# New orders of ScalarE and VectorE in the prologue of an attention and FFN kernel, and the weight casts issued at other times

## The chip, the cores and the metric

The kernel runs on the 8 cores of one Trainium2 chip. Each core computes one of the 8 sequences, with all the weights, and exchanges nothing with the others. The metric is the device time of the slowest core in microseconds.

## The reference, cut to what matters

One layer, x of shape (8, 2048, 2048) in f32, 16 heads of 128:

```
x = x + attn(layernorm(x))
x = x + ffn(layernorm(x))

attn: q = rmsnorm(x @ wq)                     per head; the first 64 of 128 columns get rope
      latent = x @ w_kv_down                  2048 -> 512
      v = latent @ wv
      k = rmsnorm(concat(rope(latent @ w_k_rope), latent @ w_k_nope))
      out = softmax(causal(q k^T / sqrt(128))) v @ wo
ffn:  h = x @ W1^T                            2048 -> 8192
      a = gelu(0.1 * clip(round(h / 0.1), -32768, 32767))
      out = a @ W2^T                          8192 -> 2048
```

## The kernel before, in words

Every product runs in bf16 with f32 sums. A block is 128 rows of the sequence; there are 16. A group is 4 heads; there are 4. Five engine programs are written out by hand, each in its own order, and meet only at semaphores.

**Prologue, slots -15 to -1.** For block k SyncE loads x (`load_x`, L531, 1 MB a load, 4 buffers up to block 11 and then 2). VectorE takes mean and variance (`stats`, L764), GpSimd the power -1/2 (`ln_pow`, L631), VectorE the shift (`shift`, L776), ScalarE writes the normalised bf16 block (`apply`, L1057). TensorE transposes it in two halves into banks 0 and 1 (`ln_t`, L1150); ScalarE copies the first half to `lb` (`first_half`, L1086, line L1088), VectorE the second (`ln_copy`, L783, line L785). The load of block k waits until `apply` of the block that held its buffer is done; SyncE also waits for the last piece of `wkv` ahead of block 4, for the second piece of `wqa` ahead of block 5 and for its fourth and last ahead of block 6.

Slot -15 holds blocks 0 to 3: the latent product (L1181), in four pieces of the weight `wkv`, and then the Q product (L1188), in four pieces of `wqa`, with `ln_t(4)` ahead of the last piece. Slot s from -14 to -3 holds the latent and Q products of block s + 18 and K and V products (L1209, L1215) of earlier blocks, with `ln_t` of the next block behind the first product. Slots -2 and -1 hold the last K and V products.

**Norm and rope of Q and K blocks.** Every Q and K product goes through ScalarE (square L1079 into the single buffer `sqf`, and bf16 copy L1083, in `evac`, L1064), VectorE (`reduce_rope`, L817: the sum of squares L821, and rope where the block is VectorE's), GpSimd (`root`, L664, line L667, the power -1/2), and then `norm` on VectorE (L842, lines L846 and L848) or `key_norm` on GpSimd (L669, line L675). TensorE then transposes it (`trans`, L1240) into bank 7, which all of these share: the next transpose waits until VectorE has copied the last one out (`t_out`, L860, lines L869 and L873). The order is that of the list `TSEQ`. `RED`, `NORM` and `T_AT` say which block is reduced, normalised and copied out in which slot; `RED_LATE` are the Q blocks 0 to 3. Their copies out are due in slots -14 and -13.

**Attention, slots 0 to 293.** In each slot TensorE computes scores, transposes, a piece of a projection (Q, K and V of the next group, later Wo) and weighs V; ScalarE takes the exponential. VectorE's order in a slot is: averages out, mask, V copies or Wo additions, copies out of bank 7 (`t_out`), Wo statistics, `norm`, `reduce_rope`. Wo and the second layer norm go through the blocks from the last to the first: five of the 16 within slots 236 to 293, the other eleven (i = 5 to 15 in the loops) behind the slots. Then comes the FFN.

**Casts.** W1 and W2 come as f32. GpSimd's DMAs (`cast`, L611, line L615) write them once as bf16 to memory of the chip, 128 transfers that each read 1 MB and write 0.5 MB. `CAST` says in which slot each is issued: before, 20 in slots -13 to -4, 73 in slots 1 to 193, 8 from slot 222; the 27 left over (`CAST_LEFT`) are issued in the FFN, each behind a wait for the FFN's progress. GpSimd issues them between its own instructions; its DMAs and SyncE's x loads run on the core's 16 DMA engines. The FFN reads the cast weights by 512 loads through a ring of 13 buffers.

Of the kernel before, what the change touches and what calls it, by code (L numbers as in the profile page):

```python
# [225 lines left out]
ON_DVE = [PROJ[e][0] == "Q" or (PROJ[e][1] == 0 and PROJ[e][2] in (10, 12, 14)) for e in NT]  # L226
# [36 lines left out]
T_AT = {}  # L263
# [13 lines left out]

CAST = {}
_k = 0
for _s in range(-13, -3):  # L280
    for _ in range(2):
        CAST.setdefault(_s, []).append(_k)
        _k += 1
for _s in range(1, 270):
    if (_s % 8 in (1, 4, 6) and _s < 194) or (_s >= 222 and _s % 6 == 0):
        CAST.setdefault(_s, []).append(_k)
        _k += 1
NCAST = _k
# [47 lines left out]
def build_nc():  # L336
# [111 lines left out]
    with contextlib.ExitStack() as stk:  # L448
# [158 lines left out]
        def gpsimd_prog(g):  # L607
# [23 lines left out]
            def ln_pow(k):  # L631
                g.wait_ge(s_st, k + 1)
                if k >= 2:
                    g.wait_ge(s_ln, k - 1)
                g.tensor_tensor(rr[k % 2], ve[k % 2], half[:, 0:1], OP.pow).then_inc(s_rr, 1)
# [28 lines left out]
            def root(m):  # L664
                g.wait_ge(s_tk, m + 1)
                g.wait_ge(s_red, m + 1)
                g.tensor_tensor(rs[m % 4], se[m % 4], half, OP.pow).then_inc(s_rs, 1)  # L667
# [12 lines left out]
            g.memset(qwc[0:32, :], 1.0).then_inc(s_cst, 1)  # L680
            g.wait_ge(s_bnd, 1)
            g.tensor_tensor(brt, bnd, posh, OP.pow).then_inc(s_brt, 1)
            ln_pow(4)
            ln_pow(5)
            for m in RED_LATE[:2]:
                root(m)
            ln_pow(6)
            for m in RED_LATE[2:]:
                root(m)
            for s in range(-14, END):  # L690
                c = s - P0
# [38 lines left out]
                        ln2_pow(g, i)  # L730
            for i in range(NLN, 16):
                ln2_pow(g, i)
            for j, k in enumerate(CAST_LEFT):
                g.wait_ge(s_w, 2 + 3 * j)
                cast(k)

# [6 lines left out]
        def vector_prog(v):  # L743
# [20 lines left out]
            def stats(k):  # L764
                v.wait_ge(d_xa[xs_of(k)], 16 * XCOUNT[k])
                for j in range(4):
                    v.bn_stats(bn[k % 2][:, j, :], xa[xs_of(k)][:, 512 * j:512 * j + 512])
                v.drain()
                v.bn_aggr(mv[k % 2], bn[k % 2])
                v.drain()  # L770
                if k >= 2:
                    v.wait_ge(s_rr, k - 1)
                v.tensor_scalar(ve[k % 2], mv[k % 2][:, 1:2], 1e-5, None, OP.add
                                ).then_inc(s_st, 1)

            def shift(k):  # L776
                v.wait_ge(s_rr, k + 1)
                if k >= 2:
                    v.wait_ge(s_ln, k - 1)
                v.scalar_tensor_tensor(nm[k % 2], mv[k % 2][:, 0:1], -1.0, rr[k % 2],  # L780
                                       OP.mult, OP.mult).then_inc(s_nm, 1)

            def ln_copy(k):  # L783
                v.wait_ge(s_lT, 2 * k + 2)
                v.tensor_copy(view(lb, k * 2048 + 1024, [[1, 1024]]), bankh[1]  # L785
                              ).then_inc(s_lEb, 1)
# [55 lines left out]
            def norm(m):  # L842
                b = tok[m % 4]
                v.wait_ge(s_rs, m + 1)
                v.drain()
                v.tensor_tensor(b[:, :, 0:32], view(rt1, 0, [[32, 4], [1, 32]]),  # L846
                                view(rs[m % 4], 0, [[1, 4], [0, 32]]), OP.mult)
                v.tensor_tensor(b[:, :, 32:128], b[:, :, 32:128],  # L848
                                view(rs[m % 4], 0, [[1, 4], [0, 96]]), OP.mult
                                ).then_inc(s_nv, 1)  # L850
# [92 lines left out]
            exp_bias()  # L943
            stats(4)
            shift(4)
            ln_copy(4)
            stats(5)
            shift(5)
            v.wait_ge(s_cst, 3)
            for m in RED_LATE[:2]:  # L950
                reduce_rope(m)
                norm(m)
            ln_copy(5)
            stats(6)
            for m in RED_LATE[2:]:
                reduce_rope(m)
                norm(m)
            for s in range(-14, 0):
                c = s - P0
                if c + 2 < 16:  # L960
                    shift(c + 2)
                for m in RED.get(s, []):
                    reduce_rope(m)
                    if ON_DVE[m]:
                        norm(m)
                if 5 < c + 1 < 16:
                    ln_copy(c + 1)
                evs = T_AT.get(s, [])
                for kind, a, b in evs[:1]:
                    t_out(kind, a, b)  # L970
                if c + 3 < 16:
                    stats(c + 3)
                for kind, a, b in evs[1:]:
                    t_out(kind, a, b)

            for n in range(0, END):
                a = n - 2
                if 0 <= a - 1 < NSLOT and 2 * a - 1 in ENDS:
                    av_out(ENDS[2 * a - 1])
                if 0 <= a < NSLOT and 2 * a in ENDS and kind_of(a) == "B":  # L980
                    av_out(ENDS[2 * a])
                if 1 <= n <= NSLOT:
                    mask(n - 1)
                for e in ENDED.get(n - 1, []):
                    if PROJ[e][0] == "V" and PROJ[e][3] >= 0:
                        v_copy(e)
                    if PROJ[e][0] == "W":
                        wo_add(PROJ[e][2], bank[BANK[e]], (s_pj, e + 1))
                for kind, x, y in T_AT.get(n, []):
                    t_out(kind, x, y)  # L990
                for e in ENDED.get(n - 1, []):
                    if PROJ[e][0] == "W":
                        wo_stats(PROJ[e][2])
                for m in NORM.get(n, []):
                    if ON_DVE[m]:
                        norm(m)
                for m in RED.get(n, []):
                    reduce_rope(m)
                if n in NM_AT:
                    shift2(NM_AT[n])  # L1000
                if 0 <= a < NSLOT and 2 * a in ENDS and kind_of(a) == "C":
                    av_out(ENDS[2 * a])
# [49 lines left out]
        def scalar_prog(s):  # L1052
# [36 lines left out]
                             ).then_inc(s_lEa, 1)  # L1089

            apply(0)
            for k in range(4):
                apply(k + 1)
                first_half(k)
            for e in ENDED[-15][:4]:
                evac(e)
            first_half(4)
            apply(5)
            for e in ENDED[-15][4:]:
# [49 lines left out]
        def tensor_prog(t):  # L1149
# [178 lines left out]
                    if p == 3:  # L1328
                        mm.then_inc(s_pj, 1)
            for p in range(4):  # L1330
                if p == 3:
                    ln_t(4)
                t.wait_ge(d_q0[p], 16)
                for c in range(4):
                    e = EIDX["Q", 0, c]
                    if p == 0:
                        bank_free(e)
                    for dc in range(4 * p, 4 * p + 4):
                        mm = q_mm(e, dc)
                    if p == 3:  # L1340
                        mm.then_inc(s_pj, 1)
# [175 lines left out]
```

## Time and profile before

| | |
|---|---|
| median of 3 runs | 2861.91 us (2860.28 to 2862.26) |
| the profiled execution's own time | 2866.64 us |
| its span (slowest core, core 4) | 2865.1 us; the eight cores 2851.1 to 2865.1 |
| TensorE, matmuls | busy 2739.6 us (96%) |
| TensorE, weight loads | busy 1420.8 us (50%) |
| VectorE | busy 953.9 us (33%) |
| ScalarE | busy 698.9 us (24%) |
| GpSimd | busy 409.0 us (14%) |
| VectorE L869, `t_out` of Q, 48 to qT | mean 480 ns |
| VectorE L785, `ln_copy`, 16 | mean 691 ns |
| casts, issue to landing | median 7.2 us (w1b), 8.8 us (w2b) |
| x loads, issue to landing | median 12.0 us |

The busy time of TensorE is modelled from starts, since matmuls overlap; what tells is the idle time before an instruction and what ended it. Times are counted from the first instruction of the core. The slots -14, -12, -6 and -5 begin with their latent products at 82.55, 119.45, 184.65 and 208.18 us, slot 0 with the first scores at 256.89, the FFN at 1092.70.

### The profile page before, as it was taken

How to read it: one execution, taken by the hardware profiler on the slowest of the kernel's cores; microseconds unless marked ns; L12 is line 12 of the kernel's file. 1: busy time of each engine (PE TensorE's matmuls, PEld its weight loads, DVE VectorE, ACT ScalarE, POOL GpSimd, SP SyncE). 2: the span in 40 equal slices, each digit the busy share in tenths (PEclk: the TensorE clock that was granted, in tenths of full speed). 3: DMA queues.
4: the chain of work that ended last, by engine and by line, in shares of the span. 5: the costliest groups of instructions: out<-in, count | busy, mean ns of one | idle time of the engine just before them, and what ended most of it. 6: DMA issues, size and time to landing. Idle time of an engine off the chain costs nothing.

```text
span 2865.1 us, 46135 instructions; the slowest of 8 cores (2851.1 to 2865.1 us)
## 1 busy us (share of the span) xinstructions
PE 2739.6 (96%) x16384; PEld 1420.8 (50%) x16384; DVE 953.9 (33%) x2217; ACT 698.9 (24%) x885; POOL 409.0 (14%) x711
## 2 busy tenths in 40 slices
PE   4888999999899999999999999999999999999999
PEld 3555656656566444444444444444444444444444
DVE  3655575665635444331002331001332001332000
ACT  2445666666564111110000111000111000111000
POOL 1345464554600000000000000000000000000000
PEclk8999999999999999999999999999999999999999
DMA  9497755675942447999755445565445655445562
GB/s 208 90 133 111 105 90 97 93 115 90 141 118 81 169 156 187 239 201 209 237 184 166 151 154 173 190 196 169 154 149 167 198 183 179 153 155 168 179 197 89
DMA packets 114619, 445.63 MB, mean 156 GB/s; under 512 B 13792, under 2 KB 20192, under 8 KB 106208
## 3 DMA queue, kind: packets, MB, share of 16 engines
q1 hardware_dynamic: 90432, 335.72, 36.8%
q0 software_dynamic: 14752, 90.19, 21.9%
q10 hardware_dynamic: 9216, 16.78, 1.6%
q8 instruction: 141, 2.31, 0.3%
q14 instruction: 78, 0.64, 0.1%
HBM read 499.25 MB, written 100.66 MB: 209 GB/s over the span
## 4 chain that ended last, share of the span: by engine, by line
PE 88%; POOL 3%; DVE 2%; issue 2%; DMA 2%; DVEq 1%; ACT 1%; POOLq 0%; ACTq 0%; SPq 0%
PE b L1445 15%; PE sp L1445 15%; PE b L1417 15%; PE sp L1417 15%; PE b L1188 6%; PE sp L1397 5%; PE b L1312 3%; PE sp L1283 3%; PE b L1225 2%; POOL rs L667 1%; DMA xa<-x 1%; PE b L1181 1%; PE b L1240 1%; PE b L1215 1%; DVEq L822 1%
## 5 line engine op out<-in xcount | busy, mean ns | idle before, releaser
L1129 ACT ACTIVATE act<-t 128x512 bf16<-128x512 f32 x256 | 161.3, 630 | 1382.0 <-DVE t L1032 1382.0
L1445 PE MATMUL b<-wr,act 128*128 128x512 bf16 x2048 | 443.3, 379 | 0.0
L1445 PE MATMUL sp<-wr,act 128*128 128x512 bf16 x2048 | 443.3, 379 | 0.0
L1417 PE MATMUL sp<-ln2T,wr 128*128 128x512 bf16 x2048 | 442.5, 379 | 0.0
L1417 PE MATMUL b<-ln2T,wr 128*128 128x512 bf16 x2048 | 442.4, 379 | 0.0
L1116 ACT ACTIVATE pt<-sp,nb 128x1024 bf16<-128x1024 f32 (+2 forms) x288 | 306.6, 1068 | 219.2 <-PE sp L1283 202.4
L1445 PEld LDWEIGHTS b<-wr,act 128*128 128x128 bf16 x2048 | 200.4, 98 | 241.6
L1445 PEld LDWEIGHTS sp<-wr,act 128*128 128x128 bf16 x2048 | 200.4, 98 | 241.6
L1417 PEld LDWEIGHTS b<-ln2T,wr 128*128 128x128 bf16 x2048 | 200.4, 98 | 241.6
L1417 PEld LDWEIGHTS sp<-ln2T,wr 128*128 128x128 bf16 x2048 | 200.3, 98 | 241.4
L1312 PEld LDWEIGHTS b<-vt,pt 128*128 128x128 bf16 x2176 | 147.2, 98 | 76.1 <-issue 18.4
L1312 PE MATMUL b<-vt,pt 128*128 128x129 bf16 x2176 | 174.0, 221 | 11.4 <-DVE avt L897 11.2
L1027 DVE TENSOR_SCALAR t<-b 128x512 f32<-128x512 f32 x128 | 88.5, 692 | 278.4 <-PE b L1417 278.4
L1027 DVE TENSOR_SCALAR t<-sp 128x512 f32<-128x512 f32 x128 | 88.5, 692 | 275.9 <-PE sp L1417 275.9
L667 POOL TENSOR_TENSOR rs<-se,half 128x4 f32<-128x4 f32 x128 | 140.4, 1097 | 245.2 <-DVE se L823 245.2
L1049 DVE TENSOR_TENSOR xr<-sp,xr 128x512 f32<-128x512 f32 x32 | 22.1, 692 | 418.8 <-PE sp L1445 418.8
L1049 DVE TENSOR_TENSOR xr<-b,xr 128x512 f32<-128x512 f32 x32 | 22.1, 692 | 418.8 <-PE b L1445 418.8
L1188 PE MATMUL b<-wqa,lb 128*128 128x512 bf16 x640 | 157.6, 382 | 3.6 <-DVE vt L857 3.5
L1032 DVE TENSOR_SCALAR t<-t 128x512 f32<-128x512 f32 x256 | 109.3, 427 | 42.8 <-issue 42.6
L1283 PE MATMUL sp<-qT,kT 128*128 128x256 bf16 x768 | 120.7, 274 | 2.6 <-issue 2.6
L1240 PE MATMUL b<-ident,tok 128*128 128x128 bf16 x512 | 51.2, 224 | 46.8 <-DVE tok L848 22.6
L821 DVE TENSOR_REDUCE ss<-sqf 128x4 f32<-128x512 f32 x128 | 86.7, 678 | 22.7 <-ACT sqf L1079 22.3
(154 smaller groups left out, 2303.7 us busy)
## 6 DMA issues: line engine op xcount, KB each, us to landing
wr<-w1b SPq DMA_DIRECT2D x256, 512.0 KB, 3.3
wr<-w2b SPq DMA_DIRECT2D x256, 512.0 KB, 4.1
w1b<-w1p POOLq DMA_DIRECT2D x64, 512.0 KB, 7.2
w2b<-w2p POOLq DMA_DIRECT2D x64, 512.0 KB, 8.8
xa<-x SPq DMA_DIRECT2D x16, 1024.0 KB, 12.0
xd<-x SPq DMA_DIRECT2D x16, 1024.0 KB, 5.5
x2s<-xd SPq DMA_DIRECT2D x16, 1024.0 KB, 3.8
xr<-x2s SPq DMA_DIRECT2D x64, 256.0 KB, 4.9
```

The lines of the kernel that those rows point to most:

```text
L667: g.tensor_tensor(rs[m % 4], se[m % 4], half, OP.pow).then_inc(s_rs, 1)
L821: v.tensor_reduce(ss[m % 4], sqf, axis=AX, op=OP.add).then_inc(s_sq, 1)
L1027: v.tensor_scalar(t1[k % 2], bank[4 * (tb % 2) + fc % 4], M32, -M32, OP.add, OP.add).then_inc(s_f1a, 1)
L1032: v.tensor_scalar(t2[k % 2], t1[k % 2], 32767.0, -32768.0, OP.min, OP.max).then_inc(s_f1b, 1)
L1116: s.activation(pt[n % 3][:, lo:hi], pair[n % 2][:, lo:hi], AF.Exp, bias=nb, scale=ROOT_DK).then_inc(s_exp, 1)
L1129: s.activation(act[:, fc, :], t2[fc % 2], AF.Gelu_apprx_tanh, scale=0.1).then_inc(s_gel, 1)
L1188: return t.matmul(bank[BANK[e]], lb[:, tc, dc, :], (wqb if g == 1 else wqa)[:, dc, :], start=(dc == 0), stop=(dc == 15))
L1283: mm = t.matmul(o[:, p * 256:p * 256 + 256], key, q_block(4 * g + hh, 2 * qq, 2), start=True, stop=True)
L1312: mm = t.matmul(bank[4][:, qc * 129:qc * 129 + 129], pt[n % 3][:, at:at + 128], vt[:, kt, hh, :], start=(first and qc == qcs[0]), stop=(fi ...
L1397: mm = t.matmul(bank[wi % 4], q_block(h, c, 1), wo_of(dq, h), start=(h == 0), stop=(h == 15))
L1417: mm = t.matmul(bank[4 * (tb % 2) + fc % 4], wt[:, dc * 128:(dc + 1) * 128], ln2T[:, dc, (3 - tb) * 512:(4 - tb) * 512], start=(dc == 0), ...
L1445: return t.matmul(bank[b0 + tcl], act[:, fc, tcl * 128:(tcl + 1) * 128], wt[:, fs * 512:(fs + 1) * 512], start=(fc == 0), stop=(fc == 63))
```

## The change

ScalarE copies the first half of block 3 ahead of `apply(4)`, and evacuates the four latent products ahead of it. TensorE does `ln_t(4)` one piece earlier. GpSimd does `ln_pow` 4 to 6 ahead of the roots of the four late Q blocks. VectorE's slots up to -14 are written out anew, its order within slots -13 to -1 changes where no statistics are left, and in attention `norm` goes ahead of `t_out`. The casts are 2 in slots -6 and -5, 81 in slots 1 to 193 (five in twelve), 23 from slot 222 to 288 (one in three), 5 beside the Wo of i = 5 to 9, and 17 in the FFN.

```diff
-for _s in range(-13, -3):
-    for _ in range(2):
+for _s in (-6, -5):
+    for _ in range(1):
         CAST.setdefault(_s, []).append(_k)
         _k += 1
-for _s in range(1, 270):
-    if (_s % 8 in (1, 4, 6) and _s < 194) or (_s >= 222 and _s % 6 == 0):
+for _s in range(1, 290):
+    if (_s % 12 in (1, 3, 6, 8, 10) and _s < 194) or (_s >= 222 and _s % 3 == 0):
...
 gpsimd_prog
-            ln_pow(4)
-            ln_pow(5)
-            for m in RED_LATE[:2]:
-                root(m)
-            ln_pow(6)
-            for m in RED_LATE[2:]:
+            for k in range(4, 7):
+                ln_pow(k)
+            for m in RED_LATE:
                 root(m)
...
             for i in range(NLN, 16):
                 ln2_pow(g, i)
-            for j, k in enumerate(CAST_LEFT):
+                if 5 <= i <= 9:
+                    cast(NCAST + i - 5)
+            for j, k in enumerate(CAST_LEFT[5:]):
...
 vector_prog
             stats(4)
             shift(4)
-            ln_copy(4)
             stats(5)
             shift(5)
+            ln_copy(4)
+            stats(6)
             v.wait_ge(s_cst, 3)
-            for m in RED_LATE[:2]:
-                reduce_rope(m)
-                norm(m)
-            ln_copy(5)
-            stats(6)
-            for m in RED_LATE[2:]:
-                reduce_rope(m)
-                norm(m)
-            for s in range(-14, 0):
+            for j in range(4):
+                if j == 2:
+                    ln_copy(5)
+                    t_out(*T_AT[-14][0])
+                if j == 3:
+                    shift(6)
+                    t_out(*T_AT[-14][1])
+                reduce_rope(RED_LATE[j])
+                norm(RED_LATE[j])
+            stats(7)
+            for s in range(-13, 0):
                 c = s - P0
                 if c + 2 < 16:
                     shift(c + 2)
-                for m in RED.get(s, []):
+                evs = T_AT.get(s, [])
+                red = RED.get(s, [])
+                late = c + 3 >= 16
+                for m in red[:1]:
                     reduce_rope(m)
                     if ON_DVE[m]:
                         norm(m)
-                if 5 < c + 1 < 16:
+                if not late:
+                    for m in red[1:]:
+                        reduce_rope(m)
+                        if ON_DVE[m]:
+                            norm(m)
+                if c + 1 < 16:
                     ln_copy(c + 1)
-                evs = T_AT.get(s, [])
                 for kind, a, b in evs[:1]:
                     t_out(kind, a, b)
-                if c + 3 < 16:
+                if late:
+                    for m in red[1:]:
+                        reduce_rope(m)
+                        if ON_DVE[m]:
+                            norm(m)
+                else:
                     stats(c + 3)
                 for kind, a, b in evs[1:]:
                     t_out(kind, a, b)
...
 attention, in each slot n: these three lines from behind wo_stats to ahead of t_out
+                for m in NORM.get(n, []):
+                    if ON_DVE[m]:
+                        norm(m)
                 for kind, x, y in T_AT.get(n, []):
                     t_out(kind, x, y)
...
 scalar_prog
             apply(0)
-            for k in range(4):
+            for k in range(3):
                 apply(k + 1)
                 first_half(k)
+            first_half(3)
             for e in ENDED[-15][:4]:
                 evac(e)
+            apply(4)
             first_half(4)
             apply(5)
...
 tensor_prog, the four pieces of the Q product of slot -15
             for p in range(4):
-                if p == 3:
+                if p == 2:
                     ln_t(4)
```

## Rows read from the trace of the kernel before

**Rows 1.** Span and granted clock of two cores (core: us, clock).

```profile
core 2: 2863.1 us, clock 0.990
...
core 4: 2865.1 us, clock 0.988
```

**Rows 2.** Stretches, core 4: us; PE, PEld, DVE, ACT, POOL busy; clock; DMA share; GB/s.

```profile
119.45:184.65 65.20, 62.35 (x673) 44.32 (x673) 44.75 (x114) 36.93 (x48) 37.87 (x63) 0.97 1.01 141
184.65:208.18 23.53, 12.40 (x113) 7.92 (x112) 12.13 (x30) 6.13 (x9) 8.12 (x14) 0.78 0.78 143
208.18:256.89 48.71, 40.93 (x374) 25.62 (x373) 30.04 (x78) 20.87 (x35) 30.88 (x49) 0.93 0.66 98
256.89:927.60 670.71, 625.60 (x5494) 412.68 (x5493) 398.46 (x1129) 410.79 (x486) 288.23 (x483) 0.99 0.62 103
...
1092.70:2865.10 1772.40, 1769.13 (x8209) 802.32 (x8207) 333.83 (x583) 164.66 (x258) 14.06 (x28) 1.00 0.60 178
```

**Rows 3.** TensorE in time order: start, us, what, [idle before, releaser].

```profile
30.32 3.62 PE L1181 MATMUL sp<-lb,wkv 128*128 128x128 bf16 x32
...
54.61 1.86 PE L1181 MATMUL b<-lb,wkv 128*128 128x128 bf16 x16 [19.63 <-ACT lb L1088]
...
67.84 1.03 PE L1188 MATMUL b<-wqa,lb 128*128 128x512 bf16 x4
...
90.52 3.62 PE L1188 MATMUL b<-wqa,lb 128*128 128x512 bf16 x16
103.75 0.58 PE L1240 MATMUL b<-ident,tok 128*128 128x128 bf16 x4 [9.61 <-DVE qT L869]
...
146.83 0.71 PE L1161 MATMUL sp<-ident,lna 128*128 128x128 bf16 x5 [2.85 <-issue]
...
200.41 0.58 PE L1240 MATMUL b<-ident,tok 128*128 128x128 bf16 x4 [11.13 <-DVE tok L848]
200.79 5.61 PE L1188 MATMUL sp<-wqa,lb 128*128 128x512 bf16 x16
...
251.81 0.58 PE L1240 MATMUL b<-ident,tok 128*128 128x128 bf16 x4 [4.93 <-DVE qT L869]
```

**Rows 4.** ScalarE in time order.

```profile
51.35 2.09 ACT L1061 ACTIVATE lna<-xa,nm,rr 128x2048 bf16<-128x2048 f32 x1 [22.84 <-DVE nm L780]
53.35 1.00 ACT L1088 ACTIVATE lb<-sp 128x1024 bf16<-128x1024 bf16 x1
```

**Rows 5.** The chain of waits: start, us, what.

```profile
171.86 20.55 DMA xa<-x
```

**Rows 6.** X loads issued at 53.7, and those at 86.5 and 105.4.

```profile
L532 SPq DMA_DIRECT2D xa<-x x1: 327/327/327, 53.7 to 53.7; - x1
...
DMA to landing us min/median/max: 10.0/10.0/10.0
...
L532 SPq DMA_DIRECT2D xa<-x x2: 328/328/328, 86.5 to 105.4; - x2
...
DMA to landing us min/median/max: 4.8/4.9/5.0
```

**Rows 7.** VectorE in time order.

```profile
86.98 0.69 DVE L821 TENSOR_REDUCE ss<-sqf 128x4 f32<-128x512 f32 x1 [2.83 <-ACT sqf L1079]
...
90.07 0.68 DVE L821 TENSOR_REDUCE ss<-sqf 128x4 f32<-128x512 f32 x1
...
93.75 2.46 DVE L767 BATCH_NORM_STATS2 bn<-xa 128x6 f32<-128x512 f32 x4
...
129.62 0.69 DVE L821 TENSOR_REDUCE ss<-sqf 128x4 f32<-128x512 f32 x1
...
133.25 0.67 DVE L821 TENSOR_REDUCE ss<-sqf 128x4 f32<-128x512 f32 x1
...
192.51 2.47 DVE L767 BATCH_NORM_STATS2 bn<-xa 128x6 f32<-128x512 f32 x4 [12.13 <-DMA xa<-x]
```

**Rows 8.** TensorE of core 2 in time order.

```profile
194.70 0.38 PE L1240 MATMUL b<-ident,tok 128*128 128x128 bf16 x4 [4.14 <-DVE tok L848]
```

More of the change, by code:

```diff
@@ L993, in vector_prog @@
                         wo_stats(PROJ[e][2])
-                for m in NORM.get(n, []):
-                    if ON_DVE[m]:
-                        norm(m)
                 for m in RED.get(n, []):
```

## The prediction

> **What bounds the kernel now.** I read the stretches of time first [rows 2]. In the FFN (1092.70 to 2865.10) TensorE is busy 1769.13 of 1772.40 us: nothing that the change does to other engines or to the DMA can shorten it, and the ten casts that leave it free nobody. The attention (256.89 to 927.60) is busy 625.60 of 670.71. The prologue is the loose part: TensorE works 12.40 of the 23.53 us of slot -6, and 40.93 of the 48.71 us of slots -5 to -1. So the end is set by the prologue's waits and by TensorE's work behind them, and a microsecond won in the prologue is won at the end, unless attention gives it back.
>
> Then TensorE's rows with an idle time before them [rows 3]. Each shows start, length, and in brackets the wait and its releaser. The big ones are 19.63 us ahead of the second part of the latent product (54.61, released by ScalarE's copy L1088), 9.61 at 103.75 (VectorE's copy out of the shared transpose bank), 2.85 at 146.83 that no semaphore explains ("issue"), 11.13 at 200.41, and 4.93 at 251.81. The rows of ScalarE [rows 4] explain the first: the copy for x block 3 starts at 53.35 because apply(4) stands ahead of it in the queue and waited 22.84 us. Block 3 itself had been transposed long ago. The chain of waits [rows 5] explains the 11.13: an x load that is issued at 171.86 and needs 20.55 us. Last the landings [rows 6]: two x loads ahead of the first cast take 4.8 and 5.0 us. The slow one lies among two casts per slot, at a DMA share of 1.01 [rows 2].
>
> **Part 1, ScalarE's first order.** first_half(3) no longer stands behind apply(4). Its transpose is done when the latent product starts (30.32), the copy takes 1.0 us [rows 4] and is ready by about 31, ahead of the fourth block's turn at 34.98. The whole 19.63 goes. The part behind it took 54.61 to 67.84, 13.2 us [rows 3]; some of it runs at half clock after the wait, so between 11.6 and 13.2: new end 46.6 to 48.2, say 47.5. The Q product of four blocks with ln_t(4) took 67.84 to 82.55, 14.7 us. Late is next ln_t(4), now ahead of piece 2: it needs apply(4), 51.35 + 2.09 = 53.4, unchanged because x block 4's load is unchanged. Pieces 0 and 1 (6.9 us) end at 54.4, so it doesn't wait. The last piece of wqa has landed by 53.7, since SyncE waits for it ahead of the x load issued then [rows 6]; in time. Slot -14 starts at 62.2 in place of 82.55.
>
> **Part 2, VectorE's order up to slot -13.** Here VectorE is late, not TensorE. stats(6) now stands ahead of the first reduce_rope, and x block 6 lands at 53.7 + 10.0 = 63.7 [rows 6]. Prices [rows 7]: a Q block's reduce, rope and norm 90.07 - 86.98 = 3.1 us alone and 3.6 beside GpSimd's ropes; the norm statistics 2.46 for their four passes and 0.6 behind them, 3.1; a K block's reduce 0.67 and its addition, 1.0; an ln_copy 0.69 and a t_out 0.48 (table of the profile), 0.1 less each where they follow without a wait. In order: stats(6) to 66.9; block 0 to 70.0, where TensorE (at 66.7 after L4 and ln_t(5)) has waited 3 to 4 us; block 1, ln_copy(5), t_out to 74.1; block 2, t_out, block 3 to 80.8; stats(7) to 83.9; shift waits for GpSimd, 85.0; m4 to 88.6; K reduce, ln_copy(6), t_out to 90.5, where TensorE waits again 4 to 5 us; stats(8) to 93.6 and a t_out, another 2 us. TensorE then has one transpose and one product left: slot -12 starts at about 95.5. Before it was 119.45. The gain is 24 us, and the 9.61 us wait is gone because t_out follows its block directly. I take 2 us off for half clock after these waits: 22. From slot -12 on TensorE needs 10.1 us a slot (64 latent and 16 Q products, 4 + 4 for K and V, 16 + 8 transposes, at the pitch of the undisturbed slots: the reduce of slot -11 starts at 129.62, 10.1 behind 119.45 [rows 2, 7]) and VectorE some 9.5 (3.6 + 1.0 + 0.6 + 0.9 + 3.1 and the wait for GpSimd), so TensorE leads again.
>
> **Part 3, the casts.** 18 of 20 leave the prologue and the remaining two are issued in slots -6 and -5, behind the last x load. With loads of 5 us in place of 20.55, block 14 lands 5 us behind its issue at 171.86 [rows 5], some 3 us ahead of the point at which VectorE began to wait for it, 192.51 - 12.13 = 180.4 [rows 7]. Slot -6 falls from 23.53 to 10.1: gain 13.4. Slots -12 to -7 took 65.20 [rows 2] where 6 x 10.1 = 60.5; the difference is the 2.85 at 146.83 and the slow clock behind it. I take its cause to be code that arrives late on full DMA engines, and 4.6 of gain; if it stays, zero.
> The casts go to attention (81 for 73 in slots 1 to 193, and 23 for 8 from slot 222) and five beside Wo. Attention has a DMA share of 0.62 [rows 2]; TensorE's waits there name the other engines and "issue", never a transfer, and what it needs by DMA is loaded tens of us ahead. That cover hides them. GpSimd spends some 0.55 us on an issue, and is busy 288 of 671 us: 8 more issues in 194 slots, nothing. If the cover fails see the third rival; I take 2 us for it.
>
> **Part 4, the order in the last slots.** Slots -5 to -1 took 48.71 [rows 2]. With ln_copy and the first t_out ahead of the K blocks, slot -2's first t_out comes at about 3 us instead of 8: the 4.93 wait becomes some 3.3 (it now ends with GpSimd's norm of that K), and slots -2 and -1 need 10.0 for the 13.8 us from 243.1 to 256.89. Slot -4 loses about 0.5, since its K reduce now waits behind ln_copy, and slot -3 gains 0.5. Together 3.9; bounds 0 and 7 (all three waits gone).
> In attention norm now stands ahead of t_out. Only 6 slots below 222 have both, each worth at most a t_out of 0.5: zero, bounds -2 and +2.
>
> **The sum.** Core 4, the slowest: 22 + 4.6 + 13.4 + 3.9 - 2 = 42. On core 2 the same places lose 4.14 us, not 11.13, before slot -6's transposes [rows 8], so it gains 7 to 8 less there and some 35 in all; it starts at 2863.1 for 2865.1 [rows 1]. Without the late load the cores differ mainly by their waits in attention, so the slowest may be one like core 2, a span of 2863 - 35 = 2828, or one like core 4, 2865 - 42 = 2823; I take 2825. The profiled execution took 2866.64 for a span of 2865.1, 1.5 more, and 4.7 more than the median of 2861.91. The forecast is 2825 + 1.5 - 4.7 = 2822, a gain of 40. Bounds from the parts: least 16 for parts 1 and 2, should the half clock take 8 instead of 2, + 13.4 + 0 + 0 - 6 = 23 (2839); most 24 + 4.6 + 13.4 + 7 + 2 = 51 (2811).
>
> **Rivals.**
> 1. The start is given back: VectorE's queue, not the copy, has always set slot -12, and my count of it is short. For it: VectorE is the releaser at 103.75. Against: that wait arose because t_out stood behind four blocks and two statistics. It would leave parts 3 and 4, 22 us minus 2: 2842.
> 2. The clock. TensorE falls to 1.2 GHz after waits: the Q product at 200.79, behind 11.13 us of idle time, needs 5.61 us where the one at 90.52 needs 3.62 [rows 3]. The new order has three waits of 2 to 5 us close together. If slots -14 to -12 ran at half clock throughout, they would lose some 6 beside VectorE's chain and 10 in slot -12: 2822 + 16 = 2838. Against: the one at 90.52 kept its speed, though TensorE had just waited for block 0's norm (86.98 + 3.1) [rows 7]. The Trainium skill's TensorE: Matmul & The Clock Gate, HAM oscillation, speaks of a kernel whose work between waits never got warm; by that rule this rival holds.
> 3. Slower than before. The casts now lie beside attention, where TensorE runs through its code fastest (5494 matmuls in 671 us), and each late piece of code costs what slots -12 to -7 lost to one, 65.2 - 60.5 = 4.7 us with its slow clock. It decides from nine more such stalls, 9 x 4.7 = 42; 12 of them give 2822 + 56 = 2878. For it: the wait at 146.83 came while the DMA was full. Against: eight more casts move the share of 0.62 by about 0.03.
> 4. The x loads stay slow because the eight cores read the same memory at once: half of part 3's 13.4 is lost, 2829. Against: the two loads of 4.8 and 5.0 us were made by all cores at once too.
>
> **How the numbers follow.** The forecast has 0.80, rival 1 0.05, rival 2 0.06, rival 3 0.03, rival 4 0.06. The range 2811 to 2838 holds the forecast's bounds, rival 4 and just rival 2. Faster by over 0.2% (5.7 us, about what a measurement can tell) in all but rival 3 and a sliver beside it: 0.96; within 0.2% 0.01; slower 0.03.
>
> **What would show it.** In the profile after: no wait of TensorE on ScalarE's L1088 copy; slot -12's latent product at 95 to 97 and slot -6 of 10 us; x loads of about 5 us from block 9 on; the first scores at 211 to 215; attention of 667 to 675; an FFN of 1772. Wrong would be: "issue" waits in attention beyond 10 us on the slowest core, an x load over 10 us behind block 9, or a granted clock under 0.8 between 60 and 110.

## The result, and the profile after

The changed kernel takes 2834.98 us (median of 4 runs), the kernel before 2862.09 us beside it: a ratio of 0.9903, 95% interval 0.9883 to 0.9922, so 27 us faster. The forecast was 2822 with a range of 2811 to 2838. The direction held, the time lies in the range, and the point is 13 us too low. One of the four executions, at 3149.59 us, was disturbed: such executions are part of no ratio given here, but the medians count them, and without it this one would be 2833.17. The profiled execution took 2833.17 us, for a span of 2831.6.

The first lines show the cores (columns as in [rows 1]), the next ones the stretches of core 2, the slowest, cut at the same events as in [rows 2] (that of 95.50 to 157.40, for example, holds the slots -12 to -7). Slot -14 begins at 62.4, slot -12 at 95.5, slot -6 at 157.4, slot -5 at 167.5, slot 0 at 218.8, the end of attention is 893.8, and the FFN begins at 1059.2.

```profile
core 2: 2831.6 us, clock 0.994
core 3: 2824.2 us, clock 0.996
core 4: 2827.4 us, clock 0.995
```

```profile
62.40:95.50 33.10, 23.68 (x232) 15.51 (x233) 24.98 (x69) 13.66 (x19) 11.20 (x15) 0.89 0.42 140
95.50:157.40 61.90, 61.58 (x669) 44.90 (x674) 48.33 (x123) 36.93 (x48) 33.04 (x54) 0.98 0.16 55
157.40:167.50 10.10, 10.05 (x113) 7.27 (x113) 7.99 (x21) 6.16 (x8) 5.98 (x10) 1.00 0.25 95
167.50:218.80 51.30, 41.00 (x370) 25.44 (x373) 30.67 (x79) 20.85 (x35) 28.04 (x45) 0.93 0.39 63
218.80:893.80 675.00, 619.46 (x5397) 412.15 (x5489) 396.69 (x1129) 410.72 (x486) 301.65 (x508) 0.99 0.82 120
893.80:1059.20 165.40, 164.50 (x883) 80.45 (x901) 82.01 (x146) 23.03 (x11) 8.66 (x16) 1.00 0.53 172
1059.20:2831.60 1772.40, 1760.53 (x8045) 802.36 (x8207) 334.00 (x583) 164.47 (x258) 9.52 (x18) 1.00 0.58 175
```

Slot -6 needs 10.10 us in place of 23.53, and slots -12 to -7 need 61.90 in place of 65.20 [rows 2]. The DMA share of this stretch has fallen from 1.01 to 0.16. The next row is the one that doesn't fit: slots -5 to -1 need 51.30 us, where they needed 48.71 before and 44.8 were predicted. The DMA share of attention rose from 0.62 to 0.82, a rise of 0.20 where the prediction had argued with some 0.03.

TensorE in time order shows why (columns as in [rows 3]); first up to slot -12, then from slot -5 on:

```profile
45.98 0.81 PE L1204 MATMUL b<-wqa,lb 128*128 128x512 bf16 x3
...
51.81 1.03 PE L1204 MATMUL b<-wqa,lb 128*128 128x512 bf16 x4
54.56 0.61 PE L1171 MATMUL sp<-ident,lna 128*128 128x128 bf16 x8 [1.72 <-ACT lna L1075]
...
62.35 3.74 PE L1197 MATMUL b<-lb,wkv 128*128 128x128 bf16 x64
...
69.03 0.38 PE L1256 MATMUL b<-ident,tok 128*128 128x128 bf16 x4 [2.04 <-DVE tok L847]
...
74.41 1.03 PE L1231 MATMUL sp<-wv,latT 128*128 128x512 bf16 x4
76.38 3.73 PE L1197 MATMUL b<-lb,wkv 128*128 128x128 bf16 x64 [0.95 <-ACT lb L1102]
...
89.51 0.58 PE L1256 MATMUL b<-ident,tok 128*128 128x128 bf16 x4 [4.83 <-DVE qT L868]
...
92.95 0.58 PE L1256 MATMUL b<-ident,tok 128*128 128x128 bf16 x4 [1.16 <-DVE qT L868]
93.33 1.91 PE L1231 MATMUL sp<-wv,latT 128*128 128x512 bf16 x4
...
176.84 0.38 PE L1256 MATMUL b<-ident,tok 128*128 128x128 bf16 x4 [1.06 <-POOL tok L675]
...
189.28 0.38 PE L1256 MATMUL b<-ident,tok 128*128 128x128 bf16 x4 [1.18 <-POOL tok L675]
...
202.22 0.38 PE L1256 MATMUL b<-ident,tok 128*128 128x128 bf16 x4 [0.81 <-POOL tok L675]
...
206.72 1.03 PE L1225 MATMUL b<-wk,latT 128*128 128x512 bf16 x4
...
213.82 0.59 PE L1256 MATMUL b<-ident,tok 128*128 128x128 bf16 x4 [3.28 <-POOL tok L675]
```

The 19.63 and the 9.61 us of [rows 3] are gone. In the last slots almost every slot now has a wait on GpSimd's `tok`, the K block that `key_norm` writes. The row at 206.72 is the first of slot -2.

The table gives where the main points lie, as means over the eight cores (us from the start of each core), and attention with Wo as the length from slot 0 to the FFN.

| | before | predicted | after |
|---|---|---|---|
| slot -14 | 82.7 | 62.2 | 61.8 |
| slot -12 | 119.1 | 95.5 | 95.5 |
| slot -5 | 202.2 | | 167.0 |
| slot 0 | 252.5 | 211 to 215 | 218.0 |
| slot 0 to FFN | 834.1 | | 837.8 |
| FFN to the end | 1772.4 | 1772 | 1772.4 to 1773.1 |

### The profile page after: what moved, and what is told of

Read it like the earlier page. It is cut to its first block, busy times and chain, and to the rows that moved or that the text cites. A ratio compares the mean times of both kernels' runs of the same rounds, so it can differ in the third digit from the quotient of the medians.

```text
span 2831.6 us, 45836 instructions; the slowest of 8 cores (2824.2 to 2831.6 us)
## 1 busy us (share of the span) xinstructions
PE 2719.0 (96%) x16095; PEld 1417.9 (50%) x16384; DVE 952.8 (34%) x2217; ACT 698.5 (25%) x885; POOL 409.6 (14%) x711
## 4 chain that ended last, share of the span: by engine, by line
PE 88%; POOL 3%; issue 3%; DVE 2%; DMA 2%; DVEq 1%; ACT 1%; POOLq 0%; SPq 0%; ACTq 0%
PE b L1461 16%; PE sp L1461 16%; PE b L1433 16%; PE sp L1433 16%; PE b L1204 6%; PE sp L1413 5%; PE b L1328 3%; PE sp L1299 3%; PE b L1241 2%; POOL rs L667 2%; DMA wqa<-wqp 1%; PE b L1231 1%; PE b L1256 1%; DVEq L821 1%; PE b L1225 1%
## 5 line engine op out<-in xcount | busy, mean ns | idle before, releaser
L1328 PE MATMUL b<-vt,pt 128*128 128x129 bf16 x2176 | 174.0, 221 | 12.1 <-DVE avt L896 11.0
L1204 PE MATMUL b<-wqa,lb 128*128 128x512 bf16 x599 | 151.2, 384 | 4.0 <-DVE vt L856 1.8
L1413 PE MATMUL sp<-lb,qT 128*128 128x512 bf16 x385 | 89.3, 379 | 0.6
```

Source lines behind the costliest of these rows:

```text
L1204: return t.matmul(bank[BANK[e]], lb[:, tc, dc, :], (wqb if g == 1 else wqa)[:, dc, :], start=(dc == 0), stop=(dc == 15))
L1328: mm = t.matmul(bank[4][:, qc * 129:qc * 129 + 129], pt[n % 3][:, at:at + 128], vt[:, kt, hh, :], start=(first and qc == qcs[0]), stop=(fi ...
L1413: mm = t.matmul(bank[wi % 4], q_block(h, c, 1), wo_of(dq, h), start=(h == 0), stop=(h == 15))
```

## The experiments

Each kernel was compared with the kernel before on the same chip. "After" is the changed kernel.

**The start undone** (`start_old`): after, with the old orders of ScalarE, GpSimd, VectorE and TensorE up to slot -14.

```diff
-            for k in range(3):
+            for k in range(4):
                 apply(k + 1)
                 first_half(k)
-            first_half(3)
             for e in ENDED[-15][:4]:
                 evac(e)
-            apply(4)
             first_half(4)
...
+            for s in range(-14, 0):
```

> The changed kernel with ScalarE's, GpSimd's, VectorE's and TensorE's order of before up to slot -14; casts, late slots and attention as changed. Theory: slot -12 starts at 119 us again in place of 96, all 23 us of it reach the end, less what the half clock of slot -12 (11.2 for 10.1 us) gives back: 2856 to 2858. Rival (part of the start is given back later anyway): under 2850.

Ratio to before 0.9968 (0.9954 to 0.9983); its profiled execution took 2855.46 us, just under what was expected, with a span of 2853.9. Slot -12 is back at 117.4 to 119.8, slot 0 at 238.4 to 242.6. Core 4 of it, TensorE in time order:

```profile
53.41 1.87 PE L1195 MATMUL b<-lb,wkv 128*128 128x128 bf16 x16 [19.64 <-ACT lb L1102]
...
103.78 0.58 PE L1254 MATMUL b<-ident,tok 128*128 128x128 bf16 x4 [8.05 <-DVE qT L871]
```

Both waits of [rows 3] are back, and slot 0 starts 23 us later on average than in after (241.0 for 218.0). So parts 1 and 2 together are worth what was predicted, up to slot 0; of the 23 us some 20 are left in the mean of the eight spans.

**ScalarE's first order alone** (`fh3_only`): before, with this edit only.

```diff
-            for k in range(4):
+            for k in range(3):
                 apply(k + 1)
                 first_half(k)
+            first_half(3)
             for e in ENDED[-15][:4]:
                 evac(e)
+            apply(4)
             first_half(4)
```

> The kernel before with only ScalarE's first order changed (first_half(3) ahead of the evacuations, apply(4) behind them). Theory: the 19.63 us wait goes by this edit, but VectorE's old queue takes part of it back: TensorE's next wait is on VectorE's blocks, so slot -14 starts at 63 to 65 (82.5 before) and slot -12 between 100 and 112 (118 to 120 before, 95 to 96 after). The late x load of slot -6 stays, so the time is 2842 to 2855. Rival (VectorE's queue alone has set slot -12): slot -12 stays at 116 to 119 and the time within 3 us of before.

It took 2845.93 us, ratio 0.9925 (0.9903 to 0.9946). Slot -14 starts at 59.7 to 61.3 and slot -12 at 97.5 on average: both earlier than expected. TensorE of core 2:

```profile
69.06 0.58 PE L1242 MATMUL b<-ident,tok 128*128 128x128 bf16 x4 [2.60 <-DVE tok L848]
69.86 5.88 PE L1190 MATMUL b<-wqa,lb 128*128 128x512 bf16 x15 [0.22 <-issue]
82.51 0.58 PE L1242 MATMUL b<-ident,tok 128*128 128x128 bf16 x4 [6.77 <-DVE qT L869]
```

One moved copy on ScalarE brings slot -12 from 119.1 to 97.5, that is 21.6 of the 23.6 us. VectorE's whole new order, with the small edits of GpSimd and TensorE, brings the other 2.0, and 1.1 of them are left at slot -11 (107.6 here, 106.5 in after), since after's slot -12 has a longer tail of half clock. The old order waits 2.60 + 6.77 us here, the new one 2.04 + 0.34 + 0.95 + 4.83 + 1.16: the sums are the same, 9.4 and 9.3 us, with one long wait exchanged for several short ones. The new order of VectorE without ScalarE's copy was not run.

**The casts, undone and alone** (`cast_old`: after with the old schedule; `casts_only`: before with the new one, the edit shown).

```diff
-for _s in range(-13, -3):
-    for _ in range(2):
+for _s in (-6, -5):
+    for _ in range(1):
...
-for _s in range(1, 270):
-    if (_s % 8 in (1, 4, 6) and _s < 194) or (_s >= 222 and _s % 6 == 0):
+for _s in range(1, 290):
+    if (_s % 12 in (1, 3, 6, 8, 10) and _s < 194) or (_s >= 222 and _s % 3 == 0):
...
```

> The changed kernel with the casts issued as before (20 in slots -13 to -4, 73 in attention, 8 from slot 222, 27 in the FFN). Theory: the casts' share of the gain is the late x load and the code stall of the prologue, 13 to 18 us on the cores that had both, and attention gives 2.9 us back by code that arrives late (mean 'issue' 6.95 us after, 4.10 before). So 2846 to 2850 for 2835; slot -6 of 15 to 24 us again on most cores; 'issue' in attention back to some 4 us. Rival (the x loads were slow because VectorE was late, not because of the casts): slot -6 stays at 10.1 us and the time at 2835.

> The kernel before with only the new cast schedule. Theory: the slots -12 to -6 take 10.1 us each from the second on, no x load is late, slot 0 starts at 237 to 243 (248 to 257 before), attention takes 3 us longer by TensorE's issue waits (7 us a core in place of 4), and the time is 2846 to 2852. Rival (the stalls of the prologue are of the kernel's order, not of the casts): one wait of over 5 us is left between slots -10 and -5, and the time is over 2857.

`cast_old` took 2849.37 us, ratio 0.9945 (0.9928 to 0.9963). Its slot 0 starts at 228.5 to 235.0, and on every core slot -6 or slot -5 takes 16 to 24 us again. For `casts_only` there is the profiled execution's 2855.08 us and no ratio. All its slots from -11 to -6 take 10.1 us, its slot 0 starts at 238.2 on average against 252.5, and attention with Wo takes 835.9 us. The stalls of the prologue come with the casts in both kernels, and moving the casts is worth 14 us up to slot 0 whichever order VectorE has. Its 2855 is above the 2846 to 2852 that I expected: its slowest core needed 841.8 us for attention with Wo.

**VectorE's old order in slots -5 to -1** (`late_old`).

```diff
-                if not late:
-                    for m in red[1:]:
-                        reduce_rope(m)
...
+                for m in red[1:]:
+                    reduce_rope(m)
...
-                if late:
-                    for m in red[1:]:
-                        reduce_rope(m)
```

> The changed kernel with VectorE's old order in slots -5 to -1 (all reduces and norms ahead of ln_copy and the first copy out). Theory: the new order is a loss of its own, because GpSimd's K norm now waits behind ln_copy: slots -5 to -1 take 48.7 us or a little less with it undone, for 51.3; the time falls by 2.5 us to 2832. My prediction of it: 45 us with the new order and 49 with the old, so 4 us slower with it undone, 2839.

It took 2837.04 us, ratio 0.9900 (0.9880 to 0.9919), the same as after within the intervals. But slot 0 starts at 215.2 on average against 218.0: in its own stretch the old order is 2.8 us better, where I had said in part 4 that the new one would gain 3.9. Attention with Wo took 840.6 us for 837.8, which hides it in the total. Why it was longer no run shows; TensorE's waits without a releaser make up 1.2 us of it.

**A third order of the same stretch** (`late_new`): the K block that GpSimd waits for is reduced ahead of `ln_copy`; only VectorE's own K block stays behind the first `t_out`.

```diff
-                if not late:
-                    for m in red[1:]:
+                if True:
+                    for m in red[1:2] if late else red[1:]:
...
                 if late:
-                    for m in red[1:]:
+                    for m in red[2:]:
```

> The kernel after, but in slots -5 to -1 the K block that feeds GpSimd is reduced ahead of ln_copy; only VectorE's own K block stands behind the first t_out. Theory (part 4 failed because the K reduce that GpSimd waits for was put behind ln_copy): the waits of TensorE on GpSimd's tok in that stretch fall from 5 to 7 us to under 3, slots -5 to -1 take 45 to 47 us in place of 51.3, slot 0 starts at 212 to 215, and the time is 2829 to 2832 if attention keeps its length. Rival (GpSimd's own work is what is late): the stretch stays at 50 to 52 and the time at 2834 to 2836. Second rival (attention gives it back in waits without a releaser, as it seemed to in the kernel with the old late order): slot 0 at 212 to 215 and the time still 2833 to 2837.

It took 2830.34 us, ratio 0.9882 (0.9857 to 0.9906). Slots -5 to -1 take 43.9 us on average, less than expected, and slot 0 starts at 211.9. Core 2, TensorE:

```profile
177.69 0.39 PE L1256 MATMUL b<-ident,tok 128*128 128x128 bf16 x4
...
188.65 0.39 PE L1256 MATMUL b<-ident,tok 128*128 128x128 bf16 x4
...
199.36 0.39 PE L1256 MATMUL b<-ident,tok 128*128 128x128 bf16 x4
...
208.78 0.38 PE L1256 MATMUL b<-ident,tok 128*128 128x128 bf16 x4 [2.17 <-POOL tok L675]
```

These are the same four transposes that waited 1.06, 1.18, 0.81 and 3.28 us on `tok` in after. Three wait no more, and the fourth waits 2.17. The rival, that GpSimd's own work is what is late, is out for the first three. Of 6.1 us won up to slot 0, 4.4 are left in the mean of the eight spans; attention with Wo took 839.5 on average, so the second rival holds for 1.7 us. The time alone doesn't tell this kernel from after, since the two intervals overlap.

**Norm behind `t_out` in attention, as before** (`attn_old`).

```diff
-                for m in NORM.get(n, []):
-                    if ON_DVE[m]:
-                        norm(m)
                 for kind, x, y in T_AT.get(n, []):
                     t_out(kind, x, y)
...
+                for m in NORM.get(n, []):
+                    if ON_DVE[m]:
+                        norm(m)
```

> The changed kernel with norm behind t_out in attention, as before. Theory: TensorE's waits there on the copies out of the transpose bank fall from a mean of 2.6 to 0.4 us and those on norm rise from 6.6 to 7.6, the sum falls by about 1 us and the time by 1, to 2834. Rival (the casts alone made attention 3.4 us longer): no change in either kind of wait.

2833.99 us, ratio 0.9891 (0.9872 to 0.9911): not told apart from after. By TensorE's waits over 0.1 us in attention with Wo, summed per core and averaged over the cores, the new order saves 0.4 us on VectorE's `tok` (6.98 to 6.57) and loses 1.9 on `qT` (0.62 to 2.55). So by its waits the edit costs 1.5 us, inside the bounds of -2 and +2. The length, 836.5 against 837.8, agrees, but shows nothing by itself: it differs by up to 14 us between the cores of one kernel.

**Half of attention's casts** (`half_att`) **and a denser end of attention alone** (`dense_222`).

```diff
-    if (_s % 12 in (1, 3, 6, 8, 10) and _s < 194) or (_s >= 222 and _s % 3 == 0):
+    if (_s % 9 in (1, 5) and _s < 194) or (_s >= 222 and _s % 2 == 0):
...
-                if 5 <= i <= 9:
-                    cast(NCAST + i - 5)
+                if i >= 5:
+                    cast(NCAST + 2 * (i - 5))
+                    cast(NCAST + 2 * (i - 5) + 1)
```

> The kernel after with only the places of its casts changed: 43 in slots 1 to 193 (81 in after), 34 from slot 222 (23), 22 beside Wo's blocks 5 to 15 (5), 27 in the FFN (17). Theory (the casts in attention cost TensorE waits that no semaphore explains): issue waits in attention fall from 7 us a core to 3 or less, those that are left lie near casts, attention falls from 837.8 to about 833 to 834 up to the FFN, and the time is 2829 to 2832. Rival (the waits do not follow the casts): 6 to 8 us of issue waits a core stay and the time is 2834 to 2836, or more if the casts beside Wo slow that stretch.

```diff
-    if (_s % 12 in (1, 3, 6, 8, 10) and _s < 194) or (_s >= 222 and _s % 3 == 0):
+    if (_s % 11 in (1, 3, 6, 8) and _s < 194) or (_s >= 222 and _s % 2 == 0):
```

> The kernel after with 34 casts from slot 222 (23 in after) and 71 in slots 1 to 193 (81); 5 beside Wo as in after, 16 in the FFN. Theory (the cliff of half_att lies in the slots from 222, where the transfers xd and x2s of the second residual wait behind the casts): TensorE waits 15 to 45 us on ln2T, lb and xd, and the time is 2855 to 2885. Rival (the 22 casts beside Wo made it): waits on them under 6 us, 2834 to 2842.

`half_att` took 2926.45 us, ratio 1.0193 (1.0177 to 1.0209), 90 us more than either theory gave. `dense_222` took 2881.15 us (2 runs), ratio 1.0058 (1.0036 to 1.0080), and has the dense part from slot 222 alone. From slot 0 to the first Wo product behind the slots the two take 720.6 and 721.8 us on average, for 676.0 in after: that part of the loss, 45 us, comes with the dense casts from slot 222. `half_att` loses another 19 us beside Wo (180.9 for 161.8) and 11 in the FFN (1783.6 for 1772.6), which `dense_222` doesn't. Whether its 22 casts beside Wo do this or the late chain ahead of them, no run separates. TensorE of core 2 of `dense_222`, then stretches 780 to 900 of its chain of waits (start, length, what):

```profile
859.23 1.01 PE L1267 MATMUL b<-ident,lnd 128*128 128x128 bf16 x8 [30.79 <-DVE ln2T L887]
...
927.10 1.01 PE L1267 MATMUL b<-ident,lnd 128*128 128x128 bf16 x8 [17.55 <-DVE lb L881]
```

```profile
789.28 35.45 DMA x2s<-xd
824.80 32.72 DMA xd<-x
...
878.36 12.25 DMA x2s<-xd
890.68 34.90 DMA xd<-x
```

`xd` is the block of x that the residual of Wo needs, and `x2s` its store. They share the DMA engines with the casts. Times to landing of the three, five and five such transfers issued between 700 and 830 us on core 2, in before, in after and in `dense_222`:

```profile
DMA to landing us min/median/max: 10.7/29.4/33.4
```

```profile
DMA to landing us min/median/max: 10.8/13.7/45.5
```

```profile
DMA to landing us min/median/max: 32.7/35.4/58.3
```

These figures mix different transfers. The first two loads are issued together and are slow in each kernel (29.4 and 33.4 us in before, 34.0 and 45.5 in after). For the second of them VectorE waits in after, though TensorE doesn't:

```profile
  DVE xd L914: 5.0, 1
```

The first store and the load behind it tell more: 10.7 and 7.4 us in before with 8 casts from slot 222, 10.8 and 13.7 in after with 23, 35.4 and 32.7 in `dense_222` with 34. With a cast in every second slot in place of every third they are late, each behind the one before, and TensorE waits 48 us and then runs cold (granted clock 0.88 from 860 to 960).

The first 509 us of attention (slots 1 to 193 with all their casts, and some way beyond) answer the other question. The table has TensorE's "issue" waits over 0.1 us there, per core, and how long behind slot 0 the first scores start that read `lb`, some 515 us on; both are means over the eight cores.

| casts in the stretch | kernel | issue waits, us | waits over 1 us, all cores | first scores that read `lb`, us |
|---|---|---|---|---|
| 43 | `half_att` | 1.66 | 0 | 508.8 |
| 65 | `wo_more` | 3.20 | 5 | 509.2 |
| 71 | `combo2` | 3.26 | 6 | 512.4 |
| 71 | `dense_222` | 3.55 | 8 | 513.3 |
| 73 | `fh3_only` | 2.83 | 3 | 512.9 |
| 73 | before | 3.60 | 7 | 512.4 |
| 73 | `cast_old` | 4.01 | 8 | 515.2 |
| 81 | `start_old` | 3.79 | 10 | 513.3 |
| 81 | `attn_old` | 4.52 | 12 | 513.0 |
| 81 | after | 4.92 | 12 | 515.2 |
| 81 | `late_new` | 5.15 | 13 | 515.9 |
| 81 | `casts_only` | 5.34 | 14 | 513.9 |
| 81 | `late_old` | 5.40 | 16 | 515.9 |

The waits grow with the number of casts, with a scatter of 1 to 2 us between kernels that have the same number. `half_att` starts these scores 6.3 us earlier than after (508.8 for 515.2): an estimate of 0.17 us for each of 38 casts, of which the waits themselves are 3.3 us in all. It rests on this one pair; `wo_more`, with 22 casts more than `half_att`, is as early. The issue waits of `half_att` up to the FFN, 5.96 us, seemed to speak for the rival, until they were split by stretch: 1.66 where the casts are sparse and 3.57 in the 162 us where they are dense.

**The parts that held, put together** (`combo2`: `late_new`, `attn_old`, and ten casts moved from attention to the FFN; `wo_more`: six more moved to Wo).

```diff
-    if (_s % 12 in (1, 3, 6, 8, 10) and _s < 194) or (_s >= 222 and _s % 3 == 0):
+    if (_s % 11 in (1, 3, 6, 8) and _s < 194) or (_s >= 222 and _s % 3 == 0):
```

> late_new with attn_old's order in attention and a cast schedule of 71 in slots 1 to 193 (81 in after), 23 from slot 222, 5 beside Wo and 27 in the FFN (17 in after). From the runs so far: slot 0 at 212 (late_new), attention up to the FFN 837.8 - 1.3 (attn_old) - 1.4 (ten casts fewer at (332.1 - 326.7) / 38 = 0.14 us each) = 835, FFN 1772.4; so 2825 to 2829 in all. Rival (the gains of the parts aren't additive, attention gives them back): 2830 to 2833.

```diff
+    if (_s % 3 == 1 and _s < 194) or (_s >= 222 and _s % 3 == 0):
...
+                if i >= 5:
+                    cast(NCAST + i - 5)
```

> combo2 with 65 casts in slots 1 to 193, 23 from slot 222, 11 beside Wo's blocks 5 to 15 and 27 in the FFN. Theory (the stretch beside Wo has room; what broke half_att was the density from slot 222): the same or 1 us less than combo2, 2824 to 2829, no wait of TensorE on lb, ln2T or xd over 2 us. Rival (Wo's stretch itself has no room for more than the five): waits on ln2T or xd of 5 us or more, and 2835 or more.

`combo2` took 2823.92 us, ratio 0.9857 (0.9836 to 0.9878), slot 0 at 211.2, 834.9 us up to the FFN, and 1772.4 for the FFN with 27 casts. That is just below the 2825 to 2829 that I expected. It beats after by 11 us in the medians (the two intervals don't overlap), and before by 1.4%. `wo_more` took 2824.56 us, ratio 0.9859 (0.9841 to 0.9876), the same: 832.8 us up to the FFN on average, though its slowest core had 9.1 us of issue waits. Eleven casts beside Wo do no harm that shows; a higher density from slot 222 does. The slowest cores of `combo2`:

```profile
core 1: 2820.6 us, clock 0.995
...
core 3: 2821.4 us, clock 0.994
...
core 5: 2820.7 us, clock 0.995
```

## Why the prediction was right, and where it was not

**Parts 1 and 2: right in the sum, half right in the cause.** Slot -14 was predicted at 62.2 and starts at 62.4 and 61.7 on cores 2 and 4. This is in part luck, as two errors cancel: on core 2 the latent product ends at 45.98 where I had 47.5, and `ln_t(4)`, of which I had said that it doesn't wait, waits 1.72 us for `apply(4)`. The waits predicted between the slots -14 and -12 were 3 to 4, 4 to 5 and about 2 us; on core 2 they are 2.04, 4.83 and 1.16, with 0.34 and 0.95 that I had not listed. Slot -12 was predicted at 95.5 and starts at 95.5 and 96.3. The walk through VectorE's queue, instruction by instruction, gave this. Rival 1, that VectorE's queue has always set slot -12, is out. What it didn't give is the worth of the reordering: I wrote that the 9.61 us wait is gone because `t_out` follows its block directly. `fh3_only` shows that the wait shrinks to 6.77 in the old order as well, and that ScalarE's copy is 21.6 of the 23.6 us. I had walked the new queue only, and never the old queue with the earlier start.

Slot -12 took 11.0 to 11.5 us on these cores, so the half clock after the waits cost 0.9 to 1.4 of the 2 us that I had allowed. Rival 2, half clock throughout, is out: 0.89 was granted between 62.4 and 95.5, and the latent product of 76.38 needs 3.73 us like the one at 62.35, at full pitch. Its mechanism shows in pieces. On core 4 the first wait is longer, 3.51 us, and the Q product behind it needs 5.09 us where core 2, behind 2.04, needs 3.40; over the slots -14 and -13 the granted clock is 0.83 on core 4 and 0.91 on core 5. And on core 2 TensorE did fall to 1.2 GHz behind the 4.83 us of idle time: its 4 K products at 89.92 need 1.88 us and its 4 V products at 93.33 need 1.91, for 1.03 at 74.41. The Trainium skill, TensorE: Matmul & The Clock Gate, HAM oscillation, describes short pieces of work that start cold each time because of the waits between them. The trace agrees for the piece between the 4.83 and the 1.16 us, and not for the stretch as a whole.

**Part 3: right in the prologue.** All slots from -11 to -6 take 10.1 us on every core, no x load is late (5.5 to 6.6 us for those issued from 78.6 on, core 2), and the 2.85 us wait without a releaser is gone with the casts. Rival 4 is out. `cast_old` and `casts_only` show from both sides that the casts are the cause; that the 2.85 us were code that came late is not shown. In attention I had 2 us for the casts and nothing for norm's place. Undone one at a time they are worth 2.2 and 1.3 us (835.6 and 836.5 for 837.8), both together 3.7 (834.1 in before). The 2 us were near, but not by their reason: I had argued that the share of 0.62 would move by 0.03 and that this cover hides the casts. It went to 0.82. From slot 222 on 15 more casts were issued, which I had not weighed, and the eight were weighed too low as well: in the first 509 us of attention the share rose from 0.69 to 0.84 on core 4. The waits without a releaser grew from 4.10 to 6.95 us a core up to the FFN. On the slowest core they come to 9.6 us of waits over 0.15, and 10.3 with those over 0.1, just at the 10 that I had named as a sign of being wrong. Rival 3 named this mechanism, with the right place and too high a price: it wanted nine to twelve more stalls of 4.7 us, and the waits over 1 us in the first 509 us went from 7 to 12 on all eight cores together.

**Part 4: wrong, and the step that failed.** I predicted that `ln_copy` and the first `t_out` ahead of the K blocks would take 3.9 us out of slots -5 to -1. They took 51.3 us on core 2 and 51.0 on average, 6.2 more than the 44.8 predicted. I followed what becomes earlier, `t_out`, through every slot, but the K reduce that becomes later I charged in slot -4 alone, at 0.5 us. It feeds a chain on another engine, `root` and `key_norm` on GpSimd, whose end TensorE awaits in slots -5, -4 and -3: three of the four waits on `tok` in the rows above. Slot -5 went from 11.0 to 12.3 us and slot -4 from 11.9 to 14.0. The fourth wait, ahead of slot 0, I had foreseen, and its size too: 3.28 us for 3.3. But against the 4.93 of before that is a gain of 1.65, and I had booked 3.8: the slots -2 and -1 took 12.1 us (206.72 to 218.78) for the 10.0 predicted. `late_old` (48.2 us) and `late_new` (43.9 us) show that VectorE's order makes the difference. The 43.9 lie below the 44.8, by an order that I had not thought of.

**The sum.** The span was put at 2825, between 2828 for a core like core 2 and 2823 for one like core 4, and is 2831.6, on core 2. Against 2828 that is 3.6 us: slot 0 came at 218.8 where the parts give 214 for this core, and attention with Wo took 840.4 us where they give 841.7. The other 3 us are the choice of 2825. Then I took 4.7 us off because the profiled execution of before lay 4.7 above its median. After's profiled execution lies 1.8 below its median, and that only because the median counts the one execution at 3149.59; it is the 2833.17 of the other three. So the miss of 13.0 is 6.6 + 4.7 + 1.8, rounded, and the last two are half of it. That before's profiled execution was high because of the late x load of core 4 itself, which the change removes, is likely and was not tested; if so, those 4.7 us were counted twice.

The time alone would not have told the forecast from its rivals: the 2829 of rival 4 and the 2838 of rival 2 both lie nearer to 2834.98 than 2822 does. It is the rows that rule them out.

## What to carry to other kernels

A reordering makes some work earlier and other work later, and the later half has to be followed just as far, across engines, in every slot. Price each edit also against the old order with the other edits in place: here one moved copy was worth 21.6 us at slot -12, and the whole new order of VectorE behind it 2.0. Background transfers had a small price each where TensorE is busy, and a cliff where a chain of dependent transfers runs beside them; look at the longest landing of such a chain, not at the mean share.

## What the hardware showed beyond what I expected

TensorE's waits without a releaser grow with the casts issued beside them, 1.66 us a core with 43 casts, 2.8 to 4.0 with 71 to 73, 3.8 to 5.4 with 81, over the first 509 us of attention. The page of the profile lists two queues of the kind "instruction" on the same 16 DMA engines:

```profile
q8 instruction: 141, 2.31, 0.3%
q14 instruction: 78, 0.64, 0.1%
```

That these packets come late behind those of the casts is my reading; the runs show only the dependence. Both queues move the same packets and bytes in before and after. The Trainium skill, DMA: Bandwidth & Descriptors, Queues, rings and completion order, says that each DMA engine serves the queue rows that have work in turn and changes only between packets. By that rule the cost would follow how often a cast is under way when code is fetched. The table fits this; no run shows it.

The cliff is steep. 34 casts from slot 222 in place of 23 raise the landing of the first `x2s` store from 10.8 to 35.4 us and of the `xd` load behind it from 13.7 to 32.7 (core 2), and the time of the kernel by 46 us.
